# Graph attention with a GRU on eight cores: packed constants, reordered steps, and the search for negatives folded into the mask eviction

## The edit

The small constants, which ScalarE's queue loaded one by one, come as one pack ("cpack") ahead of the four pieces, and the weights of the tail in another ("lpack") at the end of the loads, no longer after the last gather; the transposed features come in two halves, one of them ahead of the fourth piece. The projections are computed between the counts and the list. The scores' gather has semaphores of its own (self_in), is waited for only where the scores are added up (linear), and after the first two chunks (before: five) each chunk's gathers are issued together. VectorE evicts three quarters of every chunk as min(value x 3e38, 1) and a column of ones in the projections makes a negative entry show in the score sums; ScalarE evicts the fourth quarter and searches only that quarter for negatives. The denominators become three one-column matmuls, a reciprocal of three values to a row, and a spreading matmul against the identity, where before one matmul gave them in 384 columns. In the loop TensorE's mask sums run two quarters behind the transposes, the biased scores two steps behind, and the softmax units start one step later (CU). The diff, cut:

```diff
+BIG = 3.0e38
+CPACK = 5 * P + T + 5 + G3 + 2 * HEADS + 12
...
-        bT = sb("bT", [P, 4, 3])
+        cpack = sb("cpack", [P, CPACK])
+        opack = sb("opack", [P, R + 2 * G3])
+        lpack = sb("lpack", [P, G3 + 2 * G3 + R + 2 * RT])
...
         def on_act(c, q):
 
-            return q == QUARTERS - 1 or (q == 1 and c < CU)
+            return q == QUARTERS - 1
 
...
-        CU = last_of(0) + 2
-        A = {c: 2 * (c - CU) - 1 for c in range(CU + 1, NC)}
-        B = {c: 2 * (c - CU) for c in range(CU, NC)}
-        LOOPED = B[NC - 1] + 1
-        NCONST, NWT, NHX, NLATE = 9, 2, 3, 6
+        arg_bank = lambda n: bank[ARG[n % 2]][:, 0:G3]
+        spread_bank = by_head(bank[TB[0]][:, 0:G3])
+        CU = last_of(0) + 3
+        A = {c: 2 * (c - CU) for c in range(CU, NC)}
+        B = {c: 2 * (c - CU) + 1 for c in range(CU, NC)}
+        NBC, NSET = 6 + RT, 8 + HEADS
+        spread_before = lambda t: {u: c for c, u in group_at.items() if c + 1 < NC}.get(t, NC)
+        ends_at = {B[c]: c + 1 for c in B if unit(B[c])[1] == UT - 1}
+        group_at = {c: unit(n)[0] for n, c in ends_at.items()}
...
+            sp.dma_start(cpack[:, :], d["cpack"]).then_inc(s_const, 16)
             own = d["ownr"].rearrange("(t p) j -> p t j", p=P)
-            for s in range(PIECES):
+
+            def piece(s):
                 sp.dma_start(prow[s], own[:, :, s * PJ:(s + 1) * PJ]).then_inc(piece_in[s], 16)
-            sp.dma_start(xT, d["xT"]).then_inc(s_xT, 16)
-            sp.dma_start(ownT[:, :], d["ownT"]).then_inc(s_hx, 16)
...
-                sp.wait_ge(s_p6e, 1)
-                sp.dma_start(p_dram.rearrange("(p t) k -> p (t k)", t=T), P6[:, :, :].rearrange("p t k -> p (t k)")).then_inc(s_pd, 16)
-
...
+
+            def features(k):
+                sp.dma_start(xT[:, k * N // 2:(k + 1) * N // 2], d["xT"][:, k * N // 2:(k + 1) * N // 2]).then_inc(xT_in[k], 16)
+
+            piece(0)
+            piece(1)
+            piece(2)
+            features(0)
+            piece(3)
+            features(1)
+            sp.dma_start(opack[:, :], d["opack"]).then_inc(s_hx, 16)
+            sp.dma_start(lpack[:, :], d["lpack"]).then_inc(s_late, 16)
+
+            sp.wait_ge(s_p6e, 1)
+            sp.dma_start(p_dram.rearrange("(p t) k -> p (t k)", t=T), P6[:, :, :].rearrange("p t k -> p (t k)")).then_inc(s_pd, 16)
...
                 elif c >= RB:
                     pool.wait_ge(s_tr, QUARTERS * (c - RB + 1))
-                    pool.wait_ge(s_nrow, 2 * (c - RB + 1))
+                    pool.wait_ge(s_nrow, c - RB + 1)
                 pool.indirect_dma_start(crow(c), None, d["adj"], bass.IndirectOffsetOnAxis(gidx[:, c:c + 1], axis=0),
                                         bounds_check=last, oob_is_err=False).then_inc(adj_in[c % RB], 16)
...
             def gather_self(c):
+                if c >= RB:
+                    pool.wait_ge(s_esp, c - RB + 1)
                 pool.indirect_dma_start(selfP[:, c, :], None, p_dram, bass.IndirectOffsetOnAxis(pidx[:, c:c + 1], axis=0),
-                                        bounds_check=last, oob_is_err=False).then_inc(tab_in[c % RB], 16)
+                                        bounds_check=last, oob_is_err=False).then_inc(self_in[c % RB], 16)
...
-            for c in range(RB):
+            for c in range(2):
                 gather_tab(c)
                 gather_rows(c)
             pool.wait_ge(s_pidx, 1)
             pool.wait_ge(s_pd, 16)
-            for c in range(RB):
-                gather_self(c)
-            for c in range(RB, NC):
+            gather_self(0)
+            gather_self(1)
+            for c in range(2, NC):
                 gather_tab(c)
                 gather_self(c)
                 gather_rows(c)
...
-            dve.wait_ge(s_p6, 1)
+            dve.wait_ge(s_p6, 3)
             nc.vector.tensor_copy(P6[:, :, :].rearrange("p t k -> p (t k)"), bank[PB7][:, 0:T * 2 * HEADS]).then_inc(s_p6e, 1)
...
                     dve.wait_ge(s_e, n - MR + 1)
-                nc.vector.tensor_scalar(maskT[n % MR].rearrange("p b s -> p (b s)"), b16(n % 2), 0.0, None, ALU.is_gt).then_inc(s_evd, 1)
+                nc.vector.tensor_scalar(maskT[n % MR].rearrange("p b s -> p (b s)"), b16(n % 2), BIG, 1.0, ALU.mult, ALU.min).then_inc(s_evd, 1)
...
             def linear(c):
 
                 dve.wait_ge(s_e, QUARTERS * (c + 1))
+                nc.vector.tensor_scalar(negcnt[:, c:c + 1], bank[EB][:, EC:ECN], 0.0, None, ALU.is_lt)
                 nc.vector.tensor_reduce(lin[:, c, :], bank[EB][:, 0:EC].rearrange("p (h v) -> p h v", v=PARTS), AX.X, ALU.add).then_inc(s_eread, 1)
+                dve.wait_ge(self_in[c % RB], 16 * (c // RB + 1))
+                dve.wait_ge(s_bias, c + 1)
                 dve.wait_ge(s_eread, c + 1)
-                dve.wait_ge(s_bias, c + 1)
-                return mark(nc.vector.tensor_tensor(full[:, c, :], lin[:, c, :], selfE[:, c, :], ALU.add))
+                return mark(nc.vector.scalar_tensor_tensor(full[:, c, :], selfP[:, c, 0:HEADS], dneg[:, c:c + 1], lin[:, c, :], ALU.mult, ALU.add))
...
-            def group_out(t):
-
-                dve.wait_ge(s_den, t + 1)
-                nc.vector.tensor_scalar(rden[:, :, :], by_head(den_bank(t)), 1e-30, None, ALU.max).then_inc(s_dread, 1)
+            def rates(t):
+
                 dve.wait_ge(s_dread, t + 1)
-                link(nc.vector.reciprocal(rden[:, :, :], rden[:, :, :]))
-                dve.wait_ge(s_num, UT * (t + 1))
-                nc.vector.tensor_tensor(NS[:, :, t * P:(t + 1) * P], by_head(bank[NSB][:, 0:G3]), rden[:, :, :], ALU.mult).then_inc(s_norm, 1)
+                link(nc.vector.tensor_scalar(den[:, t, :], den[:, t, :], 1e-30, None, ALU.max))
+                nc.vector.reciprocal(rden[:, t, :], den[:, t, :]).then_inc(s_rcp, 1)
+
+            def divided(t):
+
+                dve.wait_ge(s_raw, t + 1)
+                dve.wait_ge(s_spread, t + 1)
+                nc.vector.tensor_tensor(NS[:, :, t * P:(t + 1) * P], raw[t % 2][:, :, :], spread_bank, ALU.mult).then_inc(s_norm, 1)
...
             for c in range(2):
                 bias(c, prepare(c))
...
                 for t in range(RT):
                     if last_of(t) == c - 2:
                         tile_max(t)
-                if c:
-                    m = linear(c - 1)
                 if c - 1 in B:
                     weigh(B[c - 1])
                 if c:
+                    evict(c, 1)
+                    m = linear(c - 1)
                     m = leaky(c - 1, m)
                 if 0 < c < NC - 1:
                     prepared = prepare(c + 1)
                 if c:
                     m = part(c - 1, 0, m)
-                if not on_act(c, 1):
-                    evict(c, 1)
-                if c:
                     m = left(c - 1, m)
                 if 0 < c < NC - 1:
                     bias(c + 1, prepared)
                 if c:
                     m = part(c - 1, 1, m)
-                    if c in A:
-                        weigh(A[c])
                     part(c - 1, 2, m)
+                if c == 0:
+                    evict(c, 1)
                 evict(c, 2)
-                if c in A and ends(A[c]):
-                    group_out(unit(A[c])[0])
...
 
             node_cand(dve, link, f, 0)
-            group_out(RT - 1)
+            rates(RT - 1)
             node_new(dve, link, f, 0)
+            divided(RT - 1)
...
-            def check(c, k):
-
-                i = 2 * c + k
+            def check(c, q):
+
+                i = c
                 act.wait_ge(adj_in[c % RB], 16 * (c // RB + 1))
                 if i >= 2:
                     act.wait_ge(s_nrow, i - 1)
                 else:
                     act.wait_ge(s_neg, PIECES)
-                nc.scalar.activation(dump[k], crow(c)[:, k * N // 2:(k + 1) * N // 2], ACT.Relu, scale=-1.0, accum_out=negrow[:, i:i + 1]).then_inc(s_nrow, 1)
+                nc.scalar.activation(dump[i % 2], crow(c)[:, q * QB * P:(q + 1) * QB * P], ACT.Relu, scale=-1.0, accum_out=negrow[:, i:i + 1]).then_inc(s_nrow, 1)
...
+            def group_out(t):
+
+                act.wait_ge(s_den, t + 1)
+                if t >= 2:
+                    act.wait_ge(s_norm, t - 1)
+                nc.scalar.activation(den[:, t, :], bank[NSB][:, G3:G3 + HEADS], ACT.Copy).then_inc(s_dread, 1)
+                nc.scalar.activation(raw[t % 2][:, :, :], by_head(bank[NSB][:, 0:G3]), ACT.Copy).then_inc(s_raw, 1)
+
             for c in range(NC):
                 if c in A:
                     exps(A[c])
-                if on_act(c, 1):
-                    evict(c, 1)
-                check(c, 0)
+                if c in group_at:
+                    group_out(group_at[c])
+                evict(c, 3)
                 if c:
                     score_row(c - 1)
                 for t in range(RT):
                     if last_of(t) == c - 2:
                         max_row(t)
-                evict(c, 3)
                 if c in B:
```

(157 more changed lines are left out.)

188 lines of the change are left out of this document (86 added, 102 removed).

## The computation

```python
def layer(h, node_adj, edge_adj, gat_W, gat_a, edge_W..., node_W...):   # h = x [4096,128], both adj = adj [4096,4096]
    N, H, HEADS, ALPHA, NEG_INF = 4096, 128, 3, 0.2, -9e15
    def gru(x, hs, Wih, Whh, bih, bhh):
        ir, iz, inn = jnp.split(x @ Wih.T + bih, 3, axis=1)
        hr, hz, hn = jnp.split(hs @ Whh.T + bhh, 3, axis=1)
        r, z = sigmoid(ir + hr), sigmoid(iz + hz)
        n = tanh(inn + r * hn)
        return (1 - z) * n + z * hs
    def gat_head(W, a):
        hW = h @ W
        hp, hm = (adj0 > 0) @ hW, (adj0 < 0) @ hW
        e_plus = leaky_relu(concat([hp, hm], 1) @ a, ALPHA)[:, 0]
        e_minus = leaky_relu(concat([hm, hp], 1) @ a, ALPHA)[:, 0]
        att = where(adj0 > 0, e_plus[None, :], NEG_INF)
        att = softmax(where(adj0 < 0, e_minus[None, :], att), axis=1)
        return att * adj0 @ hW
    d = diag(adj); adj0 = adj with a zero diagonal
    edge_output = gru(adj0 @ h, h, edge weights)
    edge_support = sum(gat_head(gat_W[i], gat_a[i]) for i in range(3)) / 3
    node_output = gru(edge_support, h, node weights)
    return layernorm(h + d[:, None] * edge_output + d[:, None] * node_output)
```

## Where the time went without the edit

| what | value |
|---|---|
| time, median of 3 runs | 308.76 us (308.13 to 310.17) |
| time of the profiled execution | 306.55 us |
| its span on the slowest core (core 1) | 304.7 us (cores: 297.2 to 304.7) |
| PE busy | 179.2 us, 59% |
| VectorE busy | 124.5 us, 41% |
| ScalarE busy | 122.0 us, 40% |
| GpSimd busy | 55.4 us, 18% |
| DMA | 42.14 MB, mean 138 GB/s |
| chain that ended last, by engine | PE 41%, VectorE 24%, DMA 19%, issue 6%, another core or an unknown queue 5%, ScalarE 1% |

### Its profile

The page is one execution under the profiler, slowest core; times in us unless marked ns, Lnnn a source line. Parts: engine busy times, 40 slices in busy tenths (PEclk is TensorE's granted clock), DMA queues, the critical chain, the costliest instruction groups (busy, mean ns, idle before and its releaser), DMA issues.

```text
span 304.7 us, 4034 instructions; the slowest of 8 cores (297.2 to 304.7 us)
## 1 busy us (share of the span) xinstructions
PE 179.2 (59%) x1537; PEld 126.6 (42%) x1537; DVE 124.5 (41%) x382; ACT 122.0 (40%) x158; POOL 55.4 (18%) x68
## 2 busy tenths in 40 slices
PE   0002649940027696678676776858576678988430
PEld 0002549820026464567554553435444345444420
DVE  0005170010045425553535345482635744595771
ACT  0002980050007746575944434346543436152240
POOL 9200107502333412333223121000000000000000
PEclk9999999999999999999655865596855869999795
DMA  7989924999602657326766174200000000000000
GB/s 197 313 281 311 351 87 145 303 308 327 243 21 54 231 230 285 114 73 263 287 234 226 67 286 132 110 2 0 3 0 1 2 0 0 0 2 1 0 17 25
DMA packets 9713, 42.14 MB, mean 138 GB/s; under 512 B 2699, under 2 KB 5271, under 8 KB 7929
## 3 DMA queue, kind: packets, MB, share of 16 engines
q0 software_dynamic: 3456, 28.90, 26.9%
q1 hardware_dynamic: 4624, 12.36, 12.6%
q10 hardware_dynamic: 1608, 0.57, 0.8%
HBM read 46.63 MB, written 0.36 MB: 154 GB/s over the span
## 4 chain that ended last, share of the span: by engine, by line
PE 41%; DVE 24%; DMA 19%; issue 6%; another core or an unknown queue 5%; ACT 1%; SPq 0%; DVEq 0%; POOLq 0%
PE psum L1048 13%; DMA arena<-in_ownr 11%; PE psum L1131 7%; DMA selfP<-p_rows,pidx 4%; DMA p_rows<-P 4%; DVE rden L705 3%; DVE arena L637 3%; PE psum L1122 2%; PE psum L1057 2%; DVE wgt L691 2%; DVE cmax L670 2%; PE psum L1073 2%; PE psum L1112 2%; PE psum L1091 2%
## 5 line engine op out<-in xcount | busy, mean ns | idle before, releaser
L637 DVE TENSOR_SCALAR arena<-psum 128x1024 bf16<-128x1024 bf16 x38 | 26.2, 691 | 77.0 <-PE psum L1048 77.0
L1048 PE MATMUL psum<-identb,arena 128*128 128x128 bf16 x480 | 56.7, 293 | 0.8 <-DVE P L611 0.8
L891 ACT ACTIVATE arena<-arena 128x2048 bf16<-128x2048 f32 x30 | 57.0, 1902 | 0.0
L900 ACT ACTIVATE arena<-psum 128x1024 bf16<-128x1024 bf16 x22 | 22.5, 1023 | 67.8 <-PE psum L1048 67.7
L1048 PEld LDWEIGHTS psum<-identb,arena 128*128 128x128 bf16 x480 | 43.9, 132 | 8.1 <-issue 3.9
L1057 PE MATMUL psum<-P,arena 128*128 128x9 bf16 x480 | 23.1, 172 | 31.7 <-DVE arena L637 25.1
L1131 PE MATMUL psum<-wgt,arena 128*128 128x384 f32 x48 | 28.8, 690 | 20.4 <-DVE wgt L691 17.4
L1057 PEld LDWEIGHTS psum<-P,arena 128*128 128x128 bf16 x480 | 21.1, 108 | 43.7 <-DVE arena L637 25.3
L507 POOL DMA_INDIRECT arena<-in_adj,gidx x15 | 15.0, 998 | 66.1 <-ACT arena L891 52.7
L917 ACT ACTIVATE arena<-psum 128x384 f32<-128x384 f32 x24 | 11.6, 489 | 38.0 <-PE psum L1112 37.7
L1009 PE MATMUL psum<-onesb,arena 128*128 128x1 bf16 x128 | 3.8, 165 | 30.0 <-DVE arena L558 28.5
(11 more groups left out here) (158 smaller groups left out, 256.9 us busy)
## 6 DMA issues: line engine op xcount, KB each, us to landing
arena<-in_ownr SPq DMA_DIRECT2D x4, 2048.0 KB, 22.3
arena<-in_xT SPq DMA_DIRECT2D x1, 2048.0 KB, 33.2
Wh<-in_Wh SPq DMA_DIRECT2D x2, 192.0 KB, 23.2
Wi<-in_Wi SPq DMA_DIRECT2D x2, 192.0 KB
ownT<-in_ownT SPq DMA_DIRECT2D x1, 256.0 KB, 23.9
ownx<-in_ownx SPq DMA_DIRECT2D x1, 256.0 KB
out<-arena SPq DMA_DIRECT2D x2, 128.0 KB, 1.8
arena<-in_tab,gidx POOLq DMA_INDIRECT x15, 6.9
```

The source lines that it names most:

```text
L637: nc.vector.tensor_scalar(maskT[n % MR].rearrange("p b s -> p (b s)"), b16(n % 2), 0.0, None, ALU.is_gt).then_inc(s_evd, 1)
L891: nc.scalar.activation(dump[k], crow(c)[:, k * N // 2:(k + 1) * N // 2], ACT.Relu, scale=-1.0, accum_out=negrow[:, i:i + 1]).then_inc(s_nr ...
L900: nc.scalar.activation(maskT[n % MR].rearrange("p b s -> p (b s)"), b16(n % 2), ACT.Sign).then_inc(s_eva, 1)
L1048: last = nc.tensor.transpose(b16(n % 2)[:, b * P:(b + 1) * P], high(crow(c)[:, k * P:(k + 1) * P]), identb[:, :])
```

## A guess before measuring

The prediction saw TensorE nearly idle from 46 to 87 us, waiting for projected scores, and no engine full in the loop. 308.8 less 28 (early start), 12 (loop) and 2 (tail) gave about 267 us, range 253 to 284.

## On the chip

Run time went down by 17.9%.

| kernel | time | ratio to before |
|---|---|---|
| before | 309.01 us (308.13 to 310.17) | 1 |
| changed | 253.16 us (250.93 to 253.97) | 0.821 (95% interval 0.815 to 0.827) |

The times are medians of all runs, while the ratio compares only runs in the chip's faster state, so it is not quite their quotient. The time fell by 55.9 us. The forecast was 267 us with a range of 253 to 284 us, so the time lies at the lower edge of the range, 0.2 us inside it. The profile page of the changed kernel is of core 5, its slowest: the span line, TensorE's and ScalarE's line of part 1, the chain by engine, and the groups of the mask evictions (VectorE, ScalarE) and of ScalarE's search. A last line, from the page before, is VectorE's mask evictions there.

A forecast was written before the change was run, and what follows sets the result against it.

The forecast's parts named there:

- The early start: Stretch where TensorE nearly stands still, 46 to 87 us: third chunk's step near 79 instead of 107 us, about 28 us gained.
- The loop: Seven steps from the eighth chunk's to the last: less waiting, 1.5 to 2 us off each, some 12 us gained.
- The search taken off ScalarE: In the loop from the eighth chunk's step: worth little by itself, as no engine is full there; no separate size.
- The third eviction on VectorE, the feared loss: Every step: transposes wait for VectorE, 3 us more over 15 steps, ending near 314 us; chance of slower 0.04.
- The tail: After the loop: the 2.57 us reciprocal gives way to small operations; with one unit more there, 2 us gained.

## Looking back

### Why the prediction was right in direction and short in size

The main cause of the 56 us is the order of the loop: work for which TensorE need not wait now stands where it used to wait for VectorE's weights and scores. In the seven steps that run two softmax units each, TensorE's idle time fell from 25.3 to 3.1 us on core 1, and its work from 65.8 to 49.1 us, as the granted clock of these steps rose from 0.68 to 0.93. That is 38.9 us there, and 32.9 of the 48.0 us by which core 5, the slowest after the change, got faster. That order matters is shown by runs: moving only TensorE's weighted sums and score turns later in the kernel before gave 18 us (289.9 for 308.1); putting its mask sums back from two quarters behind the transposes to one cost 14 us (266.7 for 253.2); putting half of ScalarE's search ahead of its copy of the score row cost 25 us (278.3), and the same search behind it nothing (253.1); putting VectorE's order back cost 5 us (258.2).

Point by point:

- **The early start, forecast at 28 us by the third chunk.** Right in mechanism; the size holds on half of the chip only. The third chunk's transposes began 26.3 us earlier on core 1 (75.55 us for 101.84), but 14.8 us on core 5, the slowest (83.77 for 98.55). With the gathers alone in their old order the kernel took 258.8 us, so only 6 us hang on the early gathers of scores where the time is set. Core 5 is 9 us behind core 1 already at its first score (82.85 for 73.54). The forecast's reading that TensorE all but stood still from 46 to 87 us holds from 65 us on; from 46 to 61.5 it was busy all the time with the projections, which the change moves ahead of the list. From the third chunk to the eighth score another 10.4 us (core 1) and 5.2 us (core 5) were gained, for which the forecast had no term.
- **The loop, forecast at 12 us (1.5 to 2 us from each of seven steps).** This is the term that was mis-sized most: it measured 33 us (core 5) to 39 us (core 1), 4.7 to 5.6 us a step. The forecast had the rows for it (TensorE busy 18.81 of 25 us at a clock of 0.59), read them as an engine not quite full, and took half of the idle time. Nearly all of the idle time went, and the forecast left out that the work itself shrinks when the clock stays up: eight transposes take 1.01 us at the lower level and 0.61 at the higher, a weighted sum 1.59 and 0.91. Before, the steps alternated between the two; after, core 1 stays at the higher from 140 us to the end of the loop. Of the 38.9 us on core 1, 22.2 are idle time and 16.7 shorter work. Less waiting alone did not bring this: with TensorE's weighted sums and score turns moved in the kernel before, idle time fell to 12.2 us and the clock stayed (0.65 for 0.68 on core 1, up to 0.72 on others). The Trainium skill (TensorE: Matmul & The Clock Gate, "What's actually happening") says that the slow clock is the default and activity releases it; the trace agrees, with 0.50 after TensorE was busy 1.84 of 4 us, and a rise to 1.00 after a stretch at 0.50, 124 to 136 us, in which TensorE was busy 11.84 of 12 us.
- **The search taken off ScalarE, forecast as worth little by itself.** Right. With ScalarE's search cut to a quarter in the kernel before, the time stayed (308.15 us, 0.998); with the whole search put back at the end of ScalarE's step in the changed kernel, it stayed too (253.1 us for 253.2). But its place counts: with half of it ahead of the copy of the score row the same amount cost 25 us (278.3 us), since TensorE needs that row at once in the new order. In the change the cut of the search gives nothing that a move of it would not have given.
- **The third eviction on VectorE, the feared loss.** It did not come about: 45 evictions take 31.0 us for 26.2 with 38. The seven added ones are all in the first seven steps, since from the eighth on VectorE evicted three quarters already before; the forecast counted this cost against the last seven steps, where there is none. At 38.8 of 52.2 us VectorE is not full in these. Multiply and minimum take as long as the comparison did (690 and 691 ns).
- **The tail, forecast at 2 us gained.** Wrong in sign: from the last score to the end it takes 4 to 5 us longer (51.4 for 47.5 us, 52.5 for 47.6). The reciprocal did shrink, 2.57 to 0.17 us, but one more softmax unit comes behind the loop, and TensorE is busy there for 30.9 us on core 1, 27.7 before. What else costs time there was not tried.

On the slowest core the loop's last seven steps gave 20.9 us more than forecast and the steps before them 5.2, while the early start gave 13.2 less and the tail 6.9 less: the errors cancel but for 6 us (48 measured, 42 forecast). Most of the rest of the 14 us by which the forecast was too high is that the slowest core is now another: core 5 was 5.7 us quicker than the slowest before (299.0 for 304.7). That the time still fell inside the range, by 0.2 us, is luck.

What stays open: the single edits (18, 14, 25, 5 and 6 us) can't be added up, since one is a step from the kernel before and the others are steps back from the changed one, and they touch the same waits. The earlier projections, the second quarter's eviction moved from ScalarE to VectorE in the first seven steps, the biased scores two steps behind and the new denominators were not tried by themselves. Nor was TensorE's clock changed by itself, so that its share is read from the rows, not shown by a run.

### What to carry to other kernels

A TensorE that waits a little in every step can be dearer than its idle time says, as here by 16.7 us beside 22.2: read the granted clock, and price each matmul at both levels before sizing what a better order brings. Count the waits of the step by who ends them, and give the engine something that is ready in their place; a deeper distance between producer and consumer was worth 14 us here, and the search taken away nothing. Compare cores that play the same part: which half of the chip lags can differ from chip to chip. Work on an engine with time to spare costs nothing at the end of its step, and much in front of the one result that others wait for.

### What the runs showed of the hardware that was not expected

With the new gathers the two halves of the chip drift apart: 227 to 233 us against 244 to 251 in the profiled execution of the changed kernel, where the kernel before has 297 to 305 on all cores. It was cores 4 to 7 that lagged there, and cores 0 to 3 in the run with VectorE's order put back, on another chip (250.9 to 255.6 against 234.2 to 244.9), so it isn't tied to a core's share of the work. On the lagging cores 4 to 7 VectorE stands once or twice for 5.0 to 12.8 us between 64 and 80 us with a releaser that the trace does not know, while the row gathers run; on cores 0 to 3 there is no such stop. With the gathers in the old order seven of the eight cores have none, and the halves end within 7 us of each other (medians 254.9 and 248.3). The cause was not found.

The granted clock of a trace can mislead: in the kernel before, core 1 is shown at 1.00 from 90 to 120 us (the third figure from the end below), where eight transposes take 1.01 to 1.04 us. That is what they take at 0.50 elsewhere: in the changed kernel eight transposes at 124.12 us, where 0.50 is shown, take 1.01 us.

```profile
100.00:110.00 10.00, 7.38 (x80) 5.54 (x79) 4.53 (x14) 5.69 (x7) 2.99 (x3) 1.00 0.72 272
```

The durations decide.
